# Splitting one of three comparisons over ScalarE and VectorE, with another order of the stages

### What is the reference?

```
h = xf @ W_router + b_router
Sm = softmax(h, axis=-1)
G_ek, idx_ek = top_k(Sm.T, k)          # k = 11872 // 32 = 371 tokens for each of 32 experts
tokens = xf[idx_ek]
up = tokens @ W_up[expert // 4] + b_up;   act = silu(up)
Eout = act @ W_down[expert] + b_down
y[idx_ek] += G_ek[..., None] * Eout
```

### Which lines change?

The third candidate is split: ScalarE takes the signs of 512 keys and sums them itself (`accum_out`), a second small activation turns the sum into a count in float16, and VectorE compares the other 256 keys. TensorE adds two tiles for this candidate and no constant, and `all` becomes two matmuls. The list of the stages is another one, and one list serves every step.

```diff
-        ORDER2 = [("Q", "try0"), ("F", "x"), ("Q", "add0"), ("Q", "take0"), ("D", "down0"), ("Q", "all0"), ("I", "mask"),
-                  ("Q", "digit0"), ("Q", "try1"), ("D", "down1"), ("D", "down2"), ("I", "cnt"), ("D", "out"),
-                  ("Q", "add1"), ("I", "reach"), ("Q", "take1"), ("F", "up0"), ("Q", "all1"), ("Q", "digit1"),
-                  ("Q", "try2"), ("F", "up1"), ("I", "cum"), ("F", "up2"), ("Q", "add2"), ("Q", "take2"), ("I", "idx"),
-                  ("Q", "all2"), ("Q", "digit2"), ("Q", "end")]
-        EARLY2 = [("I", "mask"), ("Q", "try0"), ("F", "x"), ("Q", "add0"), ("I", "cnt"), ("Q", "take0"), ("D", "down0"),
-                  ("I", "reach"), ("Q", "all0"), ("Q", "digit0"), ("Q", "try1"), ("D", "down1"), ("Q", "add1"),
-                  ("D", "down2"), ("D", "out"), ("Q", "take1"), ("F", "up0"), ("Q", "all1"), ("Q", "digit1"),
-                  ("Q", "try2"), ("F", "up1"), ("I", "cum"), ("F", "up2"), ("Q", "add2"), ("Q", "take2"), ("I", "idx"),
-                  ("Q", "all2"), ("Q", "digit2"), ("Q", "end")]
+        ORDER2 = [("I", "mask"), ("Q", "try0"), ("F", "x"), ("Q", "add0"), ("D", "down0"), ("Q", "take0"), ("I", "cnt"),
+                  ("D", "down1"), ("Q", "all0"), ("Q", "digit0"), ("Q", "try1"), ("I", "reach"), ("D", "down2"), ("D", "out"),
+                  ("Q", "add1"), ("Q", "take1"), ("F", "up0"), ("Q", "all1"), ("Q", "digit1"), ("I", "cum"), ("Q", "try2"),
+                  ("F", "up1"), ("Q", "add2"), ("I", "idx"), ("Q", "take2"), ("F", "up2"), ("Q", "all2"), ("Q", "digit2"), ("Q", "end")]
...
             def third_signs(r):
                 need(eng, "third_done", r.done + 1)
-                need(eng, "bykey_ps", r.done)
-                eng.activation(tried_hits[2], r.keys(), ACT.Sign, scale=-1.0, bias=third[:, :]).then_inc(S["signs_done"], 1)
+                eng.activation(tried_hits[2][:, 0:SIGNED], r.keys()[:, 0:SIGNED], ACT.Sign, scale=-1.0, bias=third[:, :],
+                               accum_out=sign_sum[:, :]).then_inc(S["signs_done"], 1)
+                eng.wait_ge(S["signs_done"], r.done + 1)
+                eng.activation(by_key[:, TRIED * EG:], half_expert[:, :], ACT.Identity, scale=sign_sum[:, :],
+                               bias=half_keys[:, :]).then_inc(S["signed_sum"], 1)
...
             def add_hits(r):
-                for i in range(TRIED):
-                    if i < TRIED - 1:
-                        need(eng, "hits_done", r.done * (TRIED - 1) + i + 1)
-                    else:
-                        eng.matmul(p_bykey[:, i * EG:(i + 1) * EG], every_key[:, :], half_keys[:, :], start=True, stop=False,
-                                   skip_group_check=True)
-                        need(eng, "signs_done", r.done + 1)
-                    for k in range(KEY_TILES):
-                        mm = eng.matmul(p_bykey[:, i * EG:(i + 1) * EG], tried_hits[i][:, k * 128:(k + 1) * 128],
-                                        (same_expert if i < TRIED - 1 else half_expert)[:, :],
-                                        start=(k == 0 and i < TRIED - 1), stop=(k == KEY_TILES - 1), skip_group_check=True)
+                for i, n in enumerate((0, 0, SIGNED)):
+                    need(eng, "hits_done", r.done * TRIED + i + 1)
+                    for k in range(n // 128, KEY_TILES):
+                        mm = eng.matmul(p_bykey[:, i * EG:(i + 1) * EG], tried_hits[i][:, k * 128:(k + 1) * 128], same_expert[:, :],
+                                        start=(k == n // 128), stop=(k == KEY_TILES - 1), skip_group_check=True)
                 mm.then_inc(S["bykey_ps"], 1)
 
             def add_all(r):
                 need(eng, "bykey_sb", r.done + 1)
-                eng.matmul(p_total, every_key[:, :], by_key[:, :], start=True, stop=True, skip_group_check=True
-                           ).then_inc(S["total_ps"], 1)
+                eng.matmul(p_total, every_key[:, :], by_key[:, 0:TRIED * EG], start=True, stop=False, skip_group_check=True)
+                need(eng, "signed_sum", r.done + 1)
+                eng.matmul(p_total[:, (TRIED - 1) * EG:], every_key[:, :], by_key[:, TRIED * EG:], start=False, stop=True,
+                           skip_group_check=True).then_inc(S["total_ps"], 1)
...
-                for i in range(TRIED - 1):
-                    eng.tensor_scalar(tried_hits[i], r.keys(), ahead[:, i:i + 1], gained[:, 0:1], ALU.subtract, ALU.is_ge
+                for i, n in enumerate((0, 0, SIGNED)):
+                    eng.tensor_scalar(tried_hits[i][:, n:KEYS], r.keys()[:, n:KEYS], ahead[:, i:i + 1], gained[:, 0:1], ALU.subtract, ALU.is_ge
                                       ).then_inc(S["hits_done"], 1)
```

More of the change, by code:

```diff
@@ L39, in audio_tower_kernel @@
     KEYS = NP // SEG
-    TRIED, KEY_TILES = 3, KEYS // 128
+    TRIED, KEY_TILES, SIGNED = 3, KEYS // 128, 512
     HIGH_ROUNDS, LOW_ROUNDS = HIGH_BITS // 2, LOW_BITS // 2
@@ L161, in audio_tower_kernel @@
         half_expert = sb("half_expert", [128, EG], f16)
-        half_keys = sb("half_keys", [128, EG], f16)
+        half_keys = sb("half_keys", [128, 1])
         third = sb("third", [128, 1])
+        sign_sum = sb("sign_sum", [128, 1])
         ladder = sb("ladder", [128, TRIED])
@@ L168, in audio_tower_kernel @@
         ahead = sb("ahead", [128, TRIED])
-        by_key = sb("by_key", [128, TRIED * EG], f16)
+        by_key = sb("by_key", [128, (TRIED + 1) * EG], f16)
         digits = sb("digits", [128, TRIED * EG])
@@ L219, in audio_tower_kernel @@
             held_act held_pe bup_in seg_ps seg_act seg_dve keys_done low_done hits_done bykey_ps bykey_sb total_ps
-            search_step third_done signs_done tied_done rest_done
+            search_step third_done signs_done signed_sum tied_done rest_done
             thr_step thr_ps thr_done mask_done cnt_ps cnt_sb cex_ps cex_sb dcum_ps dcum_sb reach_done cum_ps
@@ L355, in iteration @@
             def iteration(M, p, on):
-                for stage, what in EARLY2 if (M, p) == (0, 2) else ORDER2:
+                for stage, what in ORDER2:
                     k = p - BEHIND[stage]
@@ L540, in late_constants @@
                     eng.memset(ladder[:, i:i + 1], float(i + 1)).then_inc(S["consts_pool"], 1)
-                eng.memset(half_keys[:, :], SEG * KEYS / 2 / 128 ** 2).then_inc(S["consts_pool"], 1)
+                eng.memset(half_keys[:, :], SEG * SIGNED / 2 / 128).then_inc(S["consts_pool"], 1)
                 made[0] += 5 + TRIED
@@ L793, in part2 @@
                         need(eng, "bykey_ps", r.done + 1)
-                        eng.activation(by_key[:, :], p_bykey, ACT.Copy).then_inc(S["bykey_sb"], 1)
+                        eng.activation(by_key[:, 0:TRIED * EG], p_bykey, ACT.Copy).then_inc(S["bykey_sb"], 1)
                 if (stage, what) == ("I", "reach"):
@@ L1019, in part2 @@
                             need(eng, "thr_done", e.m + 1)
-                        need(eng, "inside_done", e.count(1, 1, back=0 if int(what[-1]) >= 2 else 1))
+                        need(eng, "inside_done", e.count(1, 1, back=0 if ORDER2.index((stage, what)) > ORDER2.index(("I", "cum")) else 1))
                         add_hits(r)
@@ L1378, in try_three @@
                 need(eng, "search_step", r.steps(1))
-                need(eng, "hits_done", (r.done + 1) * (TRIED - 1))
+                need(eng, "hits_done", (r.done + 1) * TRIED)
                 need(eng, "third_done", r.done + 1)
@@ L1385, in take_counts @@
                 need(eng, "bykey_ps", r.done + 1)
-                eng.tensor_copy(by_key[:, :], p_bykey).then_inc(S["bykey_sb"], 1)
+                eng.tensor_copy(by_key[:, 0:TRIED * EG], p_bykey).then_inc(S["bykey_sb"], 1)
             def next_digit(r):
```

### Where does the old version spend its time?

One profiled execution on the slowest core, in us unless ns is written; L12 is line 12 of the kernel. 1 busy time (PEld: TensorE's weight loads), 2 busy tenths in 40 slices (PEclk: granted clock), 3 DMA queues, 4 the chain that ended last, 5 costly groups with the idle time before them and its releaser, 6 DMA issues. The chain is left out here.

```text
span 921.8 us, 24241 instructions
## 1 busy us (share of the span) xinstructions
PE 797.5 (87%) x8156; PEld 633.2 (69%) x8156; DVE 617.2 (67%) x2233; ACT 507.8 (55%) x1074; POOL 401.6 (44%) x430
## 2 busy tenths in 40 slices
PE   4899999999999999999988344989898888988882
PEld 4677788777877788778865223767777767776671
DVE  3569888888889888988886366565665566633210
ACT  2657777776876677777774443444444454422220
POOL 6122322232213321232222200576677787778884
PEclk9899999999999999999998655877887797899987
DMA  3001202111121202120211110343334443444432
GB/s 117 2 2 45 66 23 66 48 60 32 53 64 43 62 23 64 43 64 21 64 50 33 39 23 24 87 75 69 69 71 78 86 77 71 88 79 75 92 45 20
DMA packets 70502, 51.02 MB, mean 55 GB/s; under 512 B 10240, under 2 KB 66816, under 8 KB 70432
## 3 DMA queue, kind: packets, MB, share of 16 engines
q1 hardware_dynamic: 50976, 36.37, 13.3%
q0 software_dynamic: 19456, 13.74, 10.5%
HBM read 29.84 MB, written 20.23 MB: 54 GB/s over the span
## 5 line engine op out<-in xcount | busy, mean ns | idle before, releaser
L623 POOL DMA_INDIRECT out_dram<-tqk,idx x96 | 155.5, 1620 | 50.3 <-issue 22.8
L613 POOL DMA_INDIRECT f<-token_rows,idx x96 | 97.4, 1014 | 49.4 <-issue 40.8
L563 POOL TENSOR_TENSOR wnorm<-wnorm,expo 128x6 f32<-128x6 f32 x16 | 21.2, 1323 | 204.5 <-DVE wnorm L1160 176.3
L839 PE MATMUL pa<-wc,xT 128*128 128x128 f32 x768 | 103.8, 279 | 7.2 <-DMA wc<-in_L_tok_kernel_dram 6.1
L839 PEld LDWEIGHTS pa<-wc,xT 128*128 128x128 f32 x768 | 95.6, 196 | 7.5 <-issue 7.5
L1048 PE MATMUL po<-qb 114*128 114x128 f32 (+1 forms) x576 | 93.0, 327 | 0.8 <-ACT qb L784 0.8
L1048 PEld LDWEIGHTS po<-qb 114*128 114x128 f32 (+1 forms) x576 | 86.6, 232 | 2.0 <-issue 1.4
L906 PE MATMUL pst<-sv,kt 128*128 128x136 f32 x352 | 77.1, 301 | 7.4 <-DVE state L1261 7.3
L906 PEld LDWEIGHTS pst<-sv,kt 128*128 128x128 f32 x352 | 55.8, 192 | 25.6 <-DVE state L1261 15.7
L1247 DVE TENSOR_TENSOR P<-scores,causal 128x512 f32<-128x512 f32 x96 | 65.9, 686 | 5.2 <-PE po L930 3.0
L704 ACT ACTIVATE qb<-f,turn_of 128x384 f32<-128x384 f32 x128 | 67.8, 601 | 0.0
(11 more groups left out here) (243 smaller groups left out, 1935.2 us busy)
## 6 DMA issues: line engine op xcount, KB each, us to landing
token_rows<-row SPq DMA_DIRECT2D x16, 480.0 KB, 3.0
xT<-in_x_cols_dram SPq DMA_DIRECT2D x17, 388.0 KB, 3.4
out_dram<-h SPq DMA_DIRECT2D x16, 384.0 KB, 3.1
spare<-in_L_ffn_W_up_dram SPq DMA_DIRECT2D x32, 170.5 KB
qb<-in_L_ffn_W_down_dram SPq DMA_DIRECT2D x32, 114.0 KB
xr<-in_x_rows_dram SPq DMA_DIRECT2D x17, 192.0 KB, 2.7
qb<-in_L_ffn_W_down_dram SPq DMA_DIRECT2D x32, 56.5 KB
f<-token_rows,idx POOLq DMA_INDIRECT x96
```

The source lines that it names most:

```text
L613: eng.indirect_dma_start(out=xg[0:n, e.par, t, :], out_offset=None, in_=rows[:, :], in_offset=bass.IndirectOffsetOnAxis(ap=idx[0:n, e.slot ...
L623: eng.indirect_dma_start(out=out_rows, out_offset=bass.IndirectOffsetOnAxis(ap=idx[0:n, e.slot, t:t + 1], axis=0), in_=yw[0:n, e.par, t, : ...
L839: eng.matmul(dst, xT[:, b.par, a:a + C], wc[:, t, :], start=(t == 0), stop=False)
```

### What were the times without the change?

| | |
|---|---|
| median of three runs | 921.29 us (920.08 to 922.03) |
| profiled execution | 923.5 us, its span 921.8 us |
| PE / DVE / ACT / POOL busy, share of the span | 87% / 67% / 55% / 44% |
| search of the first group alone | about 532 to 566 us of the span |
| expert steps, from the first gather on | 577 to 922 us |
| window 530 to 560: PE busy, granted clock | 12.37 of 30 us, 0.50 |
| window 600 to 700: PE busy, POOL busy, clock | 89.10, 72.93 of 100 us, 0.80 |
| window 700 to 800: PE busy, POOL busy, clock | 92.00, 77.31 of 100 us, 0.83 |
| window 800 to 860: PE busy, POOL busy, clock | 50.70, 47.93 of 60 us, 0.97 |
| L613 gather, L623 scatter (560 to 860) | mean 1017 ns, 1625 ns |

### What was predicted before the run?

GpSimd was taken to set the pace in the expert steps, about 9.7 us each, waiting where TensorE falls behind. Terms -1, -6, +9, +3 were summed as about 4 us slower: 925 us, 80% range 915 to 934 us.

### What happened to the run time?

Change in run time: +1.6%.

The changed kernel takes 934.52 us (median of 8 runs, 931.70 to 937.84), the kernel before 919.73 us beside it (8 runs): a ratio of 1.0156, 95% interval 1.0132 to 1.0181, some 14 us slower. The profiled execution after took 932.45 us, its span is 930.7 us.

The account below looks back on a forecast made before the run.

Parts of the forecast that it names:

- the later output: In expert steps, the output comes some 1.5 to 2 us later relative to the transposes, behind count, down tile, digit and comparisons.
- The search of the first group: In the 15 lone rounds of the first group's search, a shorter chain saves 0 to 1 us; summed as -1.
- The lighter TensorE: In expert steps bound by TensorE, 0.4 us less matmul work a step saves up to 6 us in sum.
- Its price: Each of about eight TensorE dips costs GpSimd up to 1 to 2 us more, 8 to 12 us; summed as +9.
- The five steps with three rounds: Mask and inside now stand ahead of the comparisons, stalling each step by 0.5 to 1 us; summed as +3.
- The way to the other side: Output has slack in most expert steps; lighter TensorE cuts GpSimd's 19.0 us waits by a third: 915 us; faster 0.30.

### Why was the prediction wrong?

The prediction said 925 us, in a range of 915 to 934, and slower; it came out slower, at 934.52 us, just above the range. The direction held, and so did the later output as the main cost; two sizes and the way in which the output costs time did not.

**Main cause.** The new order of the stages, not the split: with the new order alone the kernel took 1.0117 of the time before, with the split alone 0.9988. In the order it is mainly the output. The weighted rows are ready 5.70 us after the transposes instead of 4.15, and GpSimd, which sets the pace with 9.63 us a step, is kept waiting. With the front half of the list, output included, put back the ratio fell from 1.0156 to 1.0031, and with the old lists in the first group besides to 0.9951. Part of the differences in ratio can be the granted clock, which was 0.91 in the median execution of the changed kernel and 0.92 to 0.93 in those two; between executions of equal clock (0.922) putting the front half back still saves some 10 us. This edit also moves the count and a down tile, since the output can't come earlier without them; which of these entries matters most wasn't separated.

**The search of the first group, 0 to 1 us saved.** Right: a round takes 2.22 us instead of 2.25, and from the first to the fifteenth sum it is 33.8 us in all six kernels with the split against 34.0 and 34.1 in the two without. The third comparison puts VectorE off by 0.25 us, not by the 0.15 that were reckoned with; that changed little. ScalarE's chain of 512 signs, the read of the accumulator and the small activation ends at 536.92, ahead of the cast of the counts and so off the path.

**The lighter TensorE, -6 us.** This term failed. With the split alone the ratio was 0.9988, 1 us less, at most 4 us by its interval, and GpSimd's waits for the weighted rows were 20.5 us against 19.0 before. The step in the reasoning was to credit 0.2 us of matmuls a round in full to every step where TensorE is behind. What took the gain away wasn't tried by itself.

**The later output, 1.5 to 2 us in each step.** Right in size: 5.70 - 4.15 = 1.55 us at full clock. Its parts were only in part the ones named (count, down tile, digit, three comparisons, reach comparisons). Count, digit and comparisons stood ahead of the output on VectorE before too. New are the reach comparisons with the copy ahead of them, some 0.7 us, and that the count and a down tile stand ahead of the sum on TensorE, so that the digit is picked 0.87 us later.

**Its price, about +9 us, through eight dips of TensorE.** The sum is of the right order, but eight dips at 1 to 2 us are 8 to 16 us and not 8 to 12, and the manner was mis-seen. Putting the front half back in all steps is worth 1.25% or 11.5 us, in the steps behind the first group alone 12 us, with intervals of some 4 us to either side. The prediction took this cost to arise only in a dip of TensorE. The step from which it read that the scatter is already kept waiting by 0.5 us (715.02, idle 0.83) stands itself behind such a dip: from 697 to 709.5 us the granted clock is 0.59. At full clock the output had about 0.5 us of slack over two steps (19.3 - 18.8, the second an estimate) and now has none: the loop of gather, transposes, output, scatter and gather takes 20.4 us for two steps at a granted clock of 1.00, against 19.3 us of GpSimd's own work. So a step with two rounds pays some 0.5 us at full clock too, an estimated 9 us over sixteen of them. The prediction had to follow the scatter back to the transposes and to the landing of the gather, and never summed that loop.

**The five steps with three rounds, +3 us.** Mis-sized. With the output back in all steps, giving the first group's steps their old lists saved another 0.8% or 7 us. There the digit goes through VectorE's queue behind the mask and the inside comparison, which stood elsewhere before. With the cumulative count alone put back the kernel took 1.0143, and its wide interval leaves room for 1% at most; mask and index were not tried by themselves. The granted clock in these steps was 0.75 in the changed kernel and 0.79 before, so part of the 9 us by which they are longer (91.12 against 81.96) may be the clock. So the cause within the first group stays open.

**The way to the other side**, by which the output has slack enough and the lighter TensorE cuts GpSimd's waits by a third, to 915 us, fell for this order. Its time was reached by another kernel, with the old lists in the first group and the output back behind it: 914.31 us, 0.9951 of the time before. But that kernel ran at a higher clock (0.920 to 0.930, before 0.897 to 0.921), so the gain can't be put down to the lighter TensorE. In the steps behind the first group the new, earlier places of mask, cumulative count and index show no harm there.

In sum the prediction had -1 - 6 + 9 + 3 = +5 us, which it wrote as about 4. Measured: -1 for the split (search and TensorE together); for the order +11 with the arithmetic of before (5 to 16) and some +15.5 with the new one (934.52 against 918.98 us), of which 11.5 go with the output and what had to move with it.

What stays open is also why TensorE's clock falls to half in some steps of before (0.55 from 668 to 678 us, 0.57 from 728 to 740) and hardly in the changed kernel behind its first group. It makes single executions of either differ by more than some of these effects. The Trainium skill's page "TensorE: Matmul & The Clock Gate", section "What's actually happening", says that the array's clock starts throttled and that activity releases it. Rows of this case agree in one place: in the search, where TensorE is busy for 12.37 of 30 us, the granted clock is 0.50. In another they don't: here TensorE is busy for all of 10 us, at a clock of 0.55 (the columns are length, busy us of PE, PEld, DVE, ACT and POOL, clock, DMA share and GB/s).

```profile
668.00:678.00 10.00, 10.00 (x68) 7.58 (x68) 3.99 (x20) 3.20 (x6) 7.37 (x7) 0.55 0.40 76
```

### What carries over to other kernels?

Where one engine paces a pipeline, the slack of each piece of work it waits for is found by adding the whole loop, over as many steps as it spans, with the landing of a transfer in it; the rest of that loop may not grow past the pacing engine's own time. A list that gives the order on every engine moves work on all of them at once: an entry that is cheap on TensorE (the reach matmuls) drags a copy and comparisons of 0.7 us on VectorE ahead of the output. Executions that differ in their granted clock are best compared at equal clock: here a gain of 0.5% went with a higher clock. A wait that is long in the list and off the loop can be traded for another without moving the end (13.2 us of waits for the digit for 17.5 us of waits for inside).

### What did the runs show of the hardware?

- The accumulating activation of 128x512 takes 0.72 us, and the read of the accumulator begins 0.63 us after its start and takes 0.19 us. The second activation, of only 128x8, takes 0.39 us. The three end 1.24 us after the first begins (535.68 to 536.92); the plain activation of 128x768 took 0.94 us. ScalarE so needs longer for two thirds of the keys.
- On VectorE the comparison of 128x256 is recorded with 0.34 us, and puts off the next instruction by 0.25 us: the addition to the base starts 1.03 us after the first comparison (536.60 - 535.57), before 0.78 us (536.23 - 535.45). A third of the 768-key time of 0.43 us, about 0.15, was too little for it.
- The data of a gather lets TensorE go 4.22 us after GpSimd's record of its last part ends in the step shown. In the steps with two rounds where TensorE stood waiting for it, this took 3.3 to 4.8 us in the changed kernel, 3.2 to 4.1 before and 3.6 to 4.6 with the output back.
- In the step shown GpSimd starts a scatter 0.95 us after the end of the VectorE instruction that it waited for (721.97 to 722.92), and before the change 0.30 us after its own last instruction where the rows are there.
